# A fused recommendation tower: the first group in two units, shifted copies by TensorE, block diagonals by DMA

### What does this kernel compute?

```python
e = jnp.stack([tbl_0[ids[:, 0]], ..., tbl_38[ids[:, 38]]], axis=1)   # (512, 39, 16)
x0 = xk = e
for W in [f0, f1, f2]:               # (39*39, 128), (128*39, 128), (128*39, 128)
    b, f, d = x0.shape
    g = xk.shape[1]
    z = jnp.einsum('bfd,bgd->bfgd', x0, xk).reshape(b, f * g, d)
    xk = jnp.einsum('bpd,pm->bmd', z, W)
    outs.append(xk)
z = jnp.sum(jnp.concatenate(outs, axis=1), axis=-1)                  # (512, 384)
h = jnp.concatenate([z, dense_ctx], axis=1)
h = jnp.maximum(h @ W_top1 + b_top1, 0.0)
h = jnp.maximum(h @ W_top2 + b_top2, 0.0)
y = h @ W_top3
```

### Which lines change?

Group 0 becomes two units of 16 rows, each gathered with five gathers in place of ten. TensorE makes all shifted copies of the first unit with eight matmuls against shifted identities, into banks that VectorE reads; the second unit goes through the DMA copies and gets its layer 1 in tile 1. The gathered rows lie as (row, lane), so that one DMA reads them turned. Up to group 3 the side work has other tiles, and the loads of `w3` and of the MLP's weights come after the spreading of groups 2 and 3, not before. `w1` and `w2` are loaded on ScalarE's queue, `w2` with a semaphore for each third. From group 1 on, `x0diag` is written by eight DMAs a group instead of four GpSimd products; in group 0 by VectorE. The wait on `l1_full` in the spreading stays, in other counts.

```diff
+UNITS = [(0, GB // 2, 8, 5), (GB // 2, GB // 2, 8, 5)]
+NU = len(UNITS)
+UNIT_GATHERS = sum(gathers for *_, gathers in UNITS)
...
-LAYER1_IN = {1: (1, [0, 1]), 2: (1, [2, 3, 4, 5, 6])}
-VPAIRS_IN, PPAIRS_IN = {0: (1, VPAIRS)}, {0: (1, PPAIRS)}
+UNIT1_IN, UNIT1_BEFORE = 1, 3
+LAYER1_IN = {2: (1, [0, 1]), 3: (1, [2, 3, 4, 5, 6])}
+VPAIRS_IN = {2: (1, VPAIRS)}
+PPAIRS_IN = {1: (1, PPAIRS)}
 for group in range(2, NGROUPS):
     T0 = GT * (group - 1)
+    if group < 4:
+        LAYER1_IN.update({T0: (group, [0, 1]), T0 + 1: (group, [2, 3]), T0 + 2: (group, [4, 5, 6])})
+        VPAIRS_IN.update({T0 - 1: (group, [0, 1]), T0: (group, [3])})
+        PPAIRS_IN.update({T0 - 1: (group, [2]), T0: (group, [4, 5, 6])})
+        continue
     LAYER1_IN.update({T0 - 1: (group, [0]), T0: (group, [1, 2]), T0 + 1: (group, [3, 4]), T0 + 2: (group, [5, 6])})
     VPAIRS_IN.update({T0 - 2: (group, [0]), T0 - 1: (group, [1]), T0: (group, [3])})
...
+    PPAIRS_IN.update({T0 - 2: (group, [2]), T0 - 1: (group, [4]), T0: (group, [5, 6])})
 LAST_L1 = {T: group for T, (group, ks) in LAYER1_IN.items() if ks[-1] == NK - 1}
-X0P_IN = 1
-GATHERS_IN = {0: range(0, 2), 1: range(2, 5), 2: range(5, 7), 3: range(7, FPL)}
+X0P_IN = {2: 1}
+X0P_IN.update({GT * (group - 1) + 1: group for group in range(2, NGROUPS)})
+GATHERS_IN = {0: (2, range(0, 5)), 1: (2, range(5, FPL)), 2: (3, range(0, 5)), 3: (3, range(5, FPL))}
+for group in range(4, NGROUPS):
+    for i, ks in enumerate([range(0, 2), range(2, 5), range(5, 7), range(7, FPL)]):
+        GATHERS_IN[GT * (group - 3) + i] = (group, ks)
...
         @block.sync
         def _(sp):
+            sp.dma_start(unit_ids[:], t["unit_ids"]).then_inc(unit_ids_in, 16)
             sp.dma_start(ids[:], t["ids"]).then_inc(ids_in, 16)
-            sp.dma_start(w1[:], t["w1a"]).then_inc(w1_in, 16)
-            sp.dma_start(w1t[:, 1:NK, :], t["w1b"][:, 1:NK, :]).then_inc(w1_in, 16)
-            sp.dma_start(w1t[F0:, 0, :], t["w1b"][F0:, 0, :]).then_inc(w1_in, 16)
...
+            def spread_unit(u):
+                first, n, lanes, gathers = UNITS[u]
+                at = sum(g for *_, g in UNITS[:u])
+                sp.wait_ge(unit_rows_in[u], 16 * gathers)
+                sp.dma_start(t["unit_bounce"][u], unit_rows[0:n * lanes, at:at + gathers, :].rearrange("p f d -> p (f d)")
+                             ).then_inc(unit_bounced[u], 16)
+                sp.wait_ge(unit_bounced[u], 16)
+                sp.dma_start(x0per[0:F0, 0, first:first + n, :],
+                             t["unit_bounce"][u].rearrange("(b l) (f d) -> b (l f) d", l=lanes, d=D)[:, 0:F0, :]
+                             .rearrange("b f d -> f b d")).then_inc(unit_in[u], 16)
+                if u == 1:
+                    sp.wait_ge(unit_in[u], 16)
+                    to_pairs(0, first, n)
+            def to_pairs(group, first, n):
+                p, some = group % 2, slice(first, first + n)
+                cols = slice(first * D, (first + n) * D)
                 for start in range(F0, PER, F0):
...
+                    m = min(F0, PER - start)
+                    sp.dma_start(x0per[start:start + m, p, some, :], x0per[0:m, p, some, :]).then_inc(x0per_in[p], 16)
+                sp.wait_ge(x0per_in[p], from_unit1(group, 16 * SPT))
                 for j, start in enumerate(FACTOR_START):
...
+                    sp.dma_start(factor[j * F0:(j + 1) * F0, p, cols],
+                                 x0per[start:start + F0, p, some, :].rearrange("p b d -> p (b d)")
                                  ).then_inc(factor_in[p], 16)
                 for k in range(1, NK):
...
+                    sp.dma_start(pairs[0:PAIR_ROWS[k], p, k, cols],
+                                 x0per[k:k + PAIR_ROWS[k], p, some, :].rearrange("p b d -> p (b d)")
                                  ).then_inc(shifted_in[p][k], 16)
-            spread(0, 0)
-            spread(0, 1)
+            def spread(group):
+                p = group % 2
+                sp.wait_ge(rows_in[p], by_parity(group, 16 * FPL))
+                if group >= 2:
+                    sp.wait_ge(l1_full, after_group(group - 2))
+                sp.dma_start(t["bounce"][p], rows[:, p, :, :].rearrange("p f d -> p (f d)")).then_inc(bounced[p], 16)
+                sp.wait_ge(bounced[p], by_parity(group, 16))
+                sp.dma_start(x0per[0:F0, p, :, :],
+                             t["bounce"][p].rearrange("(b l) (f d) -> b (l f) d", l=LANES, d=D)[:, 0:F0, :]
+                             .rearrange("b f d -> f b d")).then_inc(x0_in[p], 16)
+                sp.wait_ge(x0_in[p], by_parity(group, 16))
+                to_pairs(group, 0, GB)
+            def diagonal(group):
+                p = group % 2
+                sp.wait_ge(x0pos_ready, after_group(group))
+                if group == 1:
+                    sp.wait_ge(diag_zero, 1)
+                    sp.wait_ge(const_step, CONSTS)
+                else:
+                    sp.wait_ge(gram_ready, (group - 1) * GT)
+                for r in range(TB):
+                    sp.dma_start(x0diag[r * D:(r + 1) * D, p, :, r, :], x0pos[r * D:(r + 1) * D, p, :, :]
+                                 ).then_inc(diag_in[p], 16)
+            for u in range(NU):
+                spread_unit(u)
+            spread(1)
+            spread(2)
+            diagonal(1)
+            spread(3)
             sp.dma_start(w3[:], t["f2"].rearrange("(f g) m -> g f m", g=M)).then_inc(w3_in, 16)
...
+            for group in range(2, NGROUPS):
+                diagonal(group)
+                if group + 2 < NGROUPS:
+                    spread(group + 2)
...
-            def spread_x0(group, i):
-                p = group % 2
-                if group >= 2:
-                    pool.wait_ge(gram_ready, (group - 2) * GT + i + 1)
-                pool.wait_ge(x0pos_ready, group + 1)
-                nc.gpsimd.tensor_tensor(
-                    x0diag[:, p, i, :, :], x0pos[:, p, i, :].unsqueeze(1).broadcast_to([128, TB, FP]),
-                    rowmask[:].unsqueeze(2).broadcast_to([128, TB, FP]), ALU.mult).then_inc(diag_ready, 1)
...
+            pool.wait_ge(unit_ids_in, 16)
+            nc.gpsimd.tensor_tensor(unit_row_ids[:], unit_ids[:, 0, :], unit_ids[:, 1, :], ALU.add).then_inc(ids_step, 1)
+            pool.wait_ge(ids_step, 1)
+            gather_unit(0)
...
+            gather_unit(1)
+            pool.wait_ge(ids_step, 2)
+            gather(1, range(FPL))
+            for T in range(NCH * TPC - 1):
+                fold(T)
+                if T in PPAIRS_IN and T >= GT:
+                    multiply_pairs(*PPAIRS_IN[T])
...
+            def unit0():
+                n = UNITS[0][1] * D
+                x0 = x0per[0:F0, 0, 0:n // D, :].rearrange("p b d -> p (b d)")
+                pe.wait_ge(unit_in[0], 16)
+                nc.tensor.matmul(ybank[-1][0:SPT * F0, 0:n], shift_factor[:], x0, start=True, stop=True
+                                 ).then_inc(shifted_full, 1)
+                for k in range(NK):
+                    nc.tensor.matmul(ybank[k // 2][0:SPT * F0, k % 2 * n:(k % 2 + 1) * n],
+                                     shift[:, k:k + SPT * F0], x0, start=True, stop=True).then_inc(shifted_full, 1)
+                x0_transposed(0, range(0, n // 128)).then_inc(x0p_full, 1)
+                for k in range(NK):
+                    m = PAIR_ROWS[k]
+                    pe.wait_ge(vpairs_ready, k + 1)
+                    last = nc.tensor.matmul(l1bank[:, 0:n], w1[0:m, k, :], pairs[0:m, 0, k, 0:n],
+                                            start=(k == 0), stop=(k == NK - 1))
+                last.then_inc(l1_full, 1)
+            def unit1_positions():
+                first, n, *_ = UNITS[1]
+                pe.wait_ge(unit_in[1], 16)
+                pe.wait_ge(x0pos_ready, 1)
+                x0_transposed(0, range(first // TB, (first + n) // TB)).then_inc(x0p_full, 1)
...
+                    if T == 0:
+                        pe.wait_ge(w2l_ready, next(n for n in range(W2_PIECES) if feats[-1] < w2_cut[n + 1]) + 1)
...
+                if T == 0:
+                    unit1_positions()
+                if T == UNIT1_IN:
+                    unit1_layer1()
...
+            pe.wait_ge(const_step, CONSTS)
+            pe.wait_ge(shift_step, 7)
             pe.wait_ge(w1_step, 2)
-            pe.wait_ge(const_step, CONSTS)
-            x0_positions(0).then_inc(x0p_full, 1)
...
+            act.dma_start(w1[:], t["w1a"]).then_inc(w1_in, 16)
+            act.dma_start(w1t[:, 1:NK, :], t["w1b"][:, 1:NK, :]).then_inc(w1_in, 16)
+            act.dma_start(w1t[F0:, 0, :], t["w1b"][F0:, 0, :]).then_inc(w1_in, 16)
             for n in range(W2_PIECES):
...
+                act.dma_start(w2raw[:, w2_cut[n]:w2_cut[n + 1], :],
+                              t["f1"][w2_cut[n] * M:w2_cut[n + 1] * M, :].rearrange("(f g) m -> g f m", g=M)
+                              ).then_inc(w2_in[n], 16)
             act.sem_inc(prod_ready, NA)
```

(196 more changed lines are left out.)

296 lines of the change are left out of this document (137 added, 159 removed).

### Where does the old version spend its time?

One profiled execution on the slowest core, in us unless ns is written; L12 is line 12 of the kernel. 1 busy time (PEld: TensorE's weight loads), 2 busy tenths in 40 slices (PEclk: granted clock), 3 DMA queues, 4 the chain that ended last, 5 costly groups with the idle time before them and its releaser, 6 DMA issues.

```text
span 685.7 us, 10858 instructions
## 1 busy us (share of the span) xinstructions
PE 642.7 (94%) x2866; PEld 491.2 (72%) x2866; DVE 535.4 (78%) x1309; ACT 490.4 (72%) x1674; POOL 496.7 (72%) x499
## 2 busy tenths in 40 slices
PE   0498699999999999999999999999999999999997
PEld 0156377777777777777777777778777777777877
DVE  0467498989898887879798887988799787977870
ACT  1146378888787777778787776777787777878871
POOL 6857489899999787887879887886888874552320
PEclk9999899999999999999999999999999999999999
DMA  8349312122121213030120303021130303000000
GB/s 206 87 102 268 92 35 64 56 49 71 32 88 28 91 17 101 9 106 7 39 80 16 103 13 107 3 73 46 24 96 13 106 8 108 2 2 1 0 1 1
DMA packets 52511, 40.30 MB, mean 59 GB/s; under 512 B 26664, under 2 KB 36726, under 8 KB 52449
## 3 DMA queue, kind: packets, MB, share of 16 engines
q1 hardware_dynamic: 42289, 35.76, 18.4%
q0 software_dynamic: 5120, 1.29, 1.7%
q10 hardware_dynamic: 5040, 2.56, 1.5%
HBM read 9.95 MB, written 1.31 MB: 16 GB/s over the span
## 4 chain that ended last, share of the span: by engine, by line
PE 87%; SPq 6%; DMA 4%; POOL 1%; issue 1%; ACT 0%; DVE 0%; DVEq 0%
PE ybank L428 20%; PE ybank L430 20%; PE ybank L429 20%; PE l1bank L396 12%; PE gbank L408 5%; PE aux L473 5%; DMA bounce<-rows 1%; SPq L248 1%; SPq L241 1%; POOL rows L286 1%; PE aux L500 1%; DMA x0per<-bounce 1%; DMA x0per<-x0per 1%; SPq L237 1%; PE gbank L384 1%
## 5 line engine op out<-in xcount | busy, mean ns | idle before, releaser
L594 ACT ACTIVATE prod<-ybank,x0pos 128x128 f32<-128x128 f32 x1536 | 417.1, 381 | 72.3 <-PE ybank L430 45.6
L428 PE MATMUL ybank<-w2h,x1h 128*128 128x512 f32 (+1 forms) x640 | 263.7, 412 | 10.9 <-DVE scaled L738 9.3
L738 DVE SCALAR_TENSOR_TENSOR scaled<-ybank,x0pos,scaled 128x128 f32<-128x128 f32 x704 | 198.8, 342 | 65.7 <-PE ybank L430 64.9
L430 PE MATMUL ybank<-w2h,x1l 128*128 128x512 f32 (+1 forms) x640 | 248.2, 388 | 0.0
L429 PE MATMUL ybank<-w2l,x1h 128*128 128x512 f32 (+1 forms) x640 | 247.8, 387 | 0.0
L286 POOL DMA_INDIRECT rows<-in_table,row_ids x160 | 175.9, 1099 | 42.2 <-issue 35.7
L744 DVE TENSOR_TENSOR added<-prod,added 128x512 f32<-128x512 f32 x192 | 172.3, 898 | 4.7 <-ACT prod L594 2.6
L317 POOL TENSOR_TENSOR both<-scaled,added 128x512 f32<-128x512 f32 x63 | 81.7, 1296 | 109.3 <-DVE added L744 109.1
L428 PEld LDWEIGHTS ybank<-w2h,x1h 128*128 128x128 f32 x640 | 121.2, 189 | 41.7 <-DVE scaled L738 13.6
L429 PEld LDWEIGHTS ybank<-w2l,x1h 128*128 128x128 f32 x640 | 121.2, 189 | 25.7
L430 PEld LDWEIGHTS ybank<-w2h,x1l 128*128 128x128 f32 x640 | 120.9, 189 | 23.5
(11 more groups left out here) (58 smaller groups left out, 244.4 us busy)
## 6 DMA issues: line engine op xcount, KB each, us to landing
pairs<-x0per SPq DMA_DIRECT2D x80, 234.0 KB
factor<-x0per SPq DMA_DIRECT2D x48, 78.0 KB
rows<-in_table,row_ids POOLq DMA_INDIRECT x160
gram<-in_f ACTq DMA_DIRECT2D x3, 832.0 KB, 11.2
x0per<-x0per SPq DMA_DIRECT2D x32, 78.0 KB
pairs<-x0per SPq DMA_DIRECT2D x16, 156.0 KB
bounce<-rows SPq DMA_DIRECT2D x16, 80.0 KB, 1.6
x0per<-bounce SPq DMA_DIRECT2D x48, 20.0 KB
```

What stands on the lines that cost most here:

```text
L428: nc.tensor.matmul(out, x1h[:, p, pos], high, start=True, stop=False)
L430: nc.tensor.matmul(out, x1l[:, p, pos], high, start=False, stop=True).then_inc(y_ready, 1)
L594: done = nc.scalar.activation(prod[:, n % PRODS, j * M:(j + 1) * M], ybank[q % RING][:, j * M:(j + 1) * M], ACT.Copy, scale=x0pos[:, p, i, ...
L738: last = nc.vector.scalar_tensor_tensor(out=scaled[:, slot, cols], in0=ybank[q % RING][:, cols], scalar=x0pos[:, p, i, f:f + 1], in1=start ...
```

### What were the times without the change?

| what | before |
|---|---|
| median of 3 runs (lowest to highest) | 687.49 us (686.11 to 687.99) |
| the profiled execution: its time, its span | 687.57 us, 685.7 us |
| TensorE (PE) busy in the span | 642.7 us, 94% |
| VectorE, ScalarE, GpSimd busy | 535.4, 490.4, 496.7 us |
| PE busy in 100 to 600 us | 500.0 of 500.0 us, granted clock 1.00 |
| PE busy in 76 to 84 us | 1.39 of 8.0 us |
| granted clock in 80 to 84, 84 to 88, 88 to 92 us | 0.72, 0.50, 0.93 |
| longest waits of PE up to 110 us | 23.1 us for the first turned read into `x0per`; 6.8 us for VectorE's `scaled` |
| start of the first and last `gram` product up to 110 us | 61.8 us (tile 0's), 100.0 us |
| `x0diag` products on GpSimd | 64, 852 ns each |

### What happened to the run time?

The kernel now needs 1.5% less time.

The changed kernel takes 676.91 us (median of 4 runs, 674.36 to 677.99) against 686.8 us of the kernel before in the same comparison. The ratio is 0.9849 with a 95% interval of 0.9833 to 0.9865, and the medians lie 9.9 us apart, where 26 us were forecast. The profiled execution has a span of 675.4 us.

What follows compares the result with a forecast made beforehand. TensorE, full from about 100 us, was taken as the bound, so only the start could gain: 17.6 us plus one tile of 9 us, 26.6 us. 687.5 - 26 gives 661 us, between 652 and 672.

Steps and rivals of the forecast that it cites:

- where the gain lies: TensorE is full from about 100 us, 52 tiles in 500 us, so only the start before that can gain.
- the order pays: Sync queue: group 2 spread before the loads from line 248 on; its factor lands near 65 us, before at 82.6 us.
- tile 0 near 25 us: Start of the kernel: tile 0 starts near 25 us, 17 us earlier than the first layer-2 matmul at 42.25 us before.
- unit 0 land near 18 us: Start: five gathers for ten save about 6 us, then bounce and turned read of 1.6 and 2.2 us plus issue.
- group 2's factor near 65 us: Unit 1, groups 1 and 2 take the sync queue about 15, 17 and 18 us; tile 3 wants the factor.
- 17.6 us earlier and one tile of 9 us further along: 26.6 us: Wait for group 2's factor: it comes 17.6 us earlier and at tile 3, not tile 2, 26.6 us gained.

### Why was the prediction right in direction and wrong in size?

**The main cause.** The kernel is faster because group 2 is now spread ahead of the loads of `w3` and of the MLP's weights. With this order alone the old kernel took 678.3 us against 686.8, and with the order alone taken back the changed kernel took 684.0 us against 676.9. In the old kernel VectorE waited 10.1 us in tile 2 for group 2's factor, and TensorE 6.8 us behind it, and the granted clock was 0.50 from 81.8 to 88.6 us. With the order alone VectorE does not wait for that factor, and the clock is 1.00 from 57.2 us on. All the rest of the change gives 2.7 us without the new order (684.0 against 686.8 us). On top of the new order it gives 1.4 us (676.9 against 678.3), which is not clear of noise.

**Right: where the gain lies.** The forecast said that TensorE is full from 100 us on and that only the start can pay. Tile 4 starts 11.2 us earlier and the span is 10.3 us shorter. GpSimd is busy 60 us less, 55 of them (64 products of 852 ns) by the diagonals that DMAs now write, but the lead does not grow behind tile 4: it is 10.3 us from tile 13 to the end.

**Right: the order pays.** It was named as what decides, and it is. Its size was overrated, though: the wait it removes was 10.1 us, and 8.5 us came back.

**Wrong, a term mis-sized: tile 0 near 25 us.** The forecast had unit 0 land near 18 us and tile 0 start 7 us later; the first layer-2 matmul started at 33.5 us, 8.75 us earlier than before and not 17. (The terms named for the landing, 17.8 us less 6, then 1.6 and 2.2 us, come to about 16 us.) Unit 0 landed at 19.3 us. Its last gather was issued at 11.8 instead of 15.5 us, 3.7 us earlier and not 6, since the first one started at 6.05 instead of 3.80 us. It then took 4.17 us to land beside the weight loads, against 2.33 before; the DMA engines were 81% busy in that stretch, against 7%. The shift matmuls and layer 1 took 13.2 us and not 7, because the granted clock was 0.50 (1.2 GHz) from 15.0 to 32.0 us. TensorE had been idle from 12.8 to 19.4 us. With eight filling matmuls ahead of them in place of three, the clock was 1.00 for their first 3.0 us, and they took 4.3 instead of 7.2 us. The seven half-width layer-1 matmuls took 5.9 us for unit 0 at the half clock, and 3.3 us for unit 1, in tile 1 of the changed kernel, at the full clock:

```profile
47.09 3.26 PE L461 MATMUL l1bank<-pairs,w 117*128 117x256 f32 x14
```

So by estimate the half clock cost at least 5.5 of the 8.5 us that tile 0 came late (2.9 and 2.6 us, from these times). The shifted copies by TensorE bought 0.4 us at this clock: with DMA copies for unit 0 in their place the kernel took 677.4 us. The start came earlier by means of the rest, probably of the units of half the size; that part was not run alone.

**Wrong: group 2's factor near 65 us.** This count followed the sync queue alone. The queue was free at 52.1 us, but the bounce waited until 65.99 us for gathers that the changed schedule has GpSimd issue in tiles 0 and 1, behind their folds. The factor came at 77.6 us, 5.0 us earlier than before and not 17.6. Yet an earlier factor did not bring the gain either. With seven of the ten gathers moved ahead of tile 0, the bounce started at 53.1 us and VectorE no longer waited for the factor, but tile 4 started only 0.6 us earlier and the kernel took 676.5 us. Tile 2 took 15.8 instead of 12.5 us there, with the products of GpSimd and VectorE side by side and the clock at 0.50 from 63.0 to 66.4 us.

**The step that failed** is the sum itself, "17.6 us earlier and one tile of 9 us further along: 26.6 us" (elsewhere the forecast has 9.6 us for a tile). It took the wait for group 2 as the only thing between tile 0 and tile 4, and what is gained at two places as adding up. In the traces its two terms are 5.0 us (the factor at 77.6 instead of 82.6 us) and 6.2 us (tile 4 starts 4.0 us behind the factor instead of 10.2), 11.2 us together. And the factor was hardly what tile 3 waited for. VectorE came to that place only at 75.5 us, 2.1 us before the factor:

```profile
77.64 0.69 DVE L858 TENSOR_TENSOR pairs<-x0per,factor 117x512 f32<-117x512 f32 x1 [2.14 <-DMA factor<-x0per]
```

With seven gathers ahead, and so the factor early, it came there at 75.8 us. In the old kernel with the new order alone, tiles 0 to 3 take 40.7 us, and tile 0 starts at 42.2 us. In the changed kernel they take 47.0 us from 34.6 us on. So 7.6 us of lead at tile 0 are 1.3 us at tile 4. Windows from each tile's start to the next show VectorE (third of the busy times). In the changed kernel:

```profile
34.60:41.75 7.15, 7.15 (x34) 5.73 (x33) 7.01 (x19) 6.65 (x26) 0.00 (x0) 1.00 0.36 84
41.75:52.67 10.92, 10.76 (x48) 8.49 (x47) 10.13 (x32) 7.73 (x27) 8.39 (x7) 1.00 0.41 124
52.67:65.19 12.52, 9.73 (x42) 6.88 (x41) 9.64 (x24) 7.47 (x26) 10.65 (x11) 1.00 0.15 42
65.19:81.63 16.44, 12.08 (x44) 7.74 (x43) 13.36 (x24) 7.89 (x26) 13.37 (x12) 1.00 0.35 93
```

and in the old kernel with the new order:

```profile
42.20:48.80 6.60, 6.60 (x31) 5.53 (x30) 4.81 (x15) 6.41 (x24) 3.34 (x4) 1.00 0.35 86
48.80:63.20 14.40, 11.36 (x41) 8.08 (x40) 10.39 (x26) 7.75 (x27) 8.59 (x8) 0.88 0.41 112
63.20:74.80 11.60, 11.60 (x44) 7.92 (x43) 9.80 (x21) 7.84 (x27) 10.08 (x11) 1.00 0.67 191
74.80:82.90 8.10, 8.10 (x36) 6.25 (x35) 8.03 (x20) 7.13 (x25) 7.18 (x8) 1.00 1.05 294
```

VectorE is busy 40.1 against 33.0 us, and TensorE 39.7 against 37.7. Nearly all of VectorE's 7 us is work that was done before tile 0 or by GpSimd: half of the last third of `w2l`, unit 1's seven products and the split of its layer 1, and group 0's diagonals are 6.6 us when added up. (One addition took 4.93 us instead of 0.68, but all additions of the four tiles together took 15.2 against 14.7 us.) TensorE has unit 1's layer 1 in addition, 3.3 us. Of the 6.3 us that tiles 0 to 3 are longer, this moved work is the likeliest source; it is argued from the windows, since no run took it out of these tiles. An earlier tile 0 with nothing else changed does reach tile 4: with eight filling matmuls ahead of unit 0 instead of three, tile 0 came 2.8 us earlier and tile 4 4.3 us earlier. That kernel took 674.0 us, 2.9 us less than the change, but the intervals of the two ratios overlap.

### What carries over to other kernels?

When a stall is removed, ask when the waiting engine would have come to that place by its own work; that, and not the new arrival time of the data, bounds the gain. Two savings on the way to the same point don't add up until the work between them has been counted, and work moved out of a prologue into the first tiles is likely paid for there (here argued from busy times, not run). Follow each supply chain over all its engines: here the queue was free 14 us before the gathers that it waited for had landed.

Before a rebuilding of the start, try the order of the queue: moving large loads that are needed late behind small ones that are needed soon gave 8.5 of the 9.9 us of this change in two lines.

### What did the runs show of the hardware?

An addition on VectorE with both inputs in SBUF stood for the whole of four GpSimd products. The changed kernel's timeline:

```profile
64.63 5.01 POOL L355 TENSOR_TENSOR pairs<-pairs,factor 117x512 f32<-117x512 f32 x4
...
65.27 4.93 DVE L910 TENSOR_TENSOR added<-prod,added 128x512 f32<-128x512 f32 x1
```

Alone it takes 0.68 us; here it ended at 70.2 us, 0.6 us after the last of the four. The Trainium skill, page "SBUF — State Buffer", section "SBUF: two separate sides", says that a VectorE operation with two SBUF inputs and a GpSimd operation that reads SBUF exclude each other for a whole instruction. The trace agrees, and shows more: VectorE did not get its turn between four GpSimd instructions in a row. The same addition took 3.69, 3.67 and 1.82 us in three other kernels (the changed kernel with eight filling matmuls, with the order taken back, with unit 0's copies made by DMA), where it met the four products later. Each time it ended 0.56 us after the last of them. This does not hold always: with seven of group 2's gathers ahead of tile 0 the two engines took turns, GpSimd's four products taking 1.70 to 1.74 us each and VectorE's addition and first two products 1.49, 1.75 and 1.75 us. What decides between the two cases stays open.

The granted clock fell to 0.50 even where the trace shows TensorE busy. With eight filling matmuls ahead of unit 0 it had been idle for only 2.1 us ahead of the shift matmuls, and the clock fell 3.0 us after they had begun, for 6.8 us. Waits of TensorE of 4.7 us (in the kernel with all ten gathers ahead of tile 0) and of 7.7 us (in the one with the order taken back) each came with 10.2 us at 0.50; in the latter kernel the tile behind the wait took 10.5 instead of 8.9 us. The length of the wait alone does not tell: one of 2.5 us in the old kernel came with 3.4 us at 0.50 (from 54.5 us), two of 2.8 us in the changed kernel with none. The Trainium skill, page "TensorE: Matmul & The Clock Gate", section "What's actually happening", says that the clock is set by how busy the array has been. The falls during the long waits agree with it; the fall at 22.4 us is not explained by the busy time that the profile shows.

A bounce of 80 KB took 4.5 us beside the load of the MLP's weights, in the changed kernel with the order taken back, and 1.6 us in the changed kernel, where the queue had been idle before it.
